# An attention stack on one core: products joined, queries evicted late by ScalarE, turns ahead of the norm, one wide bias product for the values

**Profile.** How to read it: one execution, slowest core, us unless ns; L and a number is a source line. 1 busy time by engine, 2 the same in 40 slices (tenths; PEclk the granted TensorE clock), 3 DMA queues, 4 the chain that set the end, 5 groups by cost and what they waited for, 6 DMA issues and landing times.

```text
span 2669.0 us, 72142 instructions
## 1 busy us (share of the span) xinstructions
PE 2628.8 (98%) x21760; PEld 2286.0 (86%) x21760; DVE 2270.7 (85%) x8415; ACT 2047.6 (77%) x7617; POOL 1098.5 (41%) x1540
## 2 busy tenths in 40 slices
PE   7999999999999999999999999999999999999998
PEld 6888888888888888888888888888888888888886
DVE  6888888888888888888888888888888888888887
ACT  4777777777777777777777777777777777777776
POOL 3343434343443434343434444343434344444332
PEclk9999999999999999999999999999999999999999
DMA  3010100000000101000000001010000000000000
GB/s 99 8 32 2 33 6 28 16 18 17 18 27 8 33 1 33 6 28 10 25 17 18 27 8 33 2 33 6 29 6 28 16 18 27 8 20 14 14 2 17
DMA packets 62526, 52.72 MB, mean 20 GB/s; under 512 B 20450, under 2 KB 62114, under 8 KB 62116
## 3 DMA queue, kind: packets, MB, share of 16 engines
q1 hardware_dynamic: 62116, 47.69, 6.0%
HBM read 30.89 MB, written 16.78 MB: 18 GB/s over the span
## 4 chain that ended last, share of the span: by engine, by line
PE 90%; ACT 4%; DVE 3%; issue 1%; POOL 1%; DMA 1%; SPq 0%; POOLq 0%; DVEq 0%; ACTq 0%
PE ps L532 15%; PE ps L534 13%; PE ps L533 12%; PE ps L677 12%; PE ps L711 11%; PE ps L696 10%; PE ps L718 4%; PE ps L737 3%; PE ps L612 3%; PE ps L600 2%; PE ps L632 2%; PE ps L556 2%; ACT prob L847 1%; PE ps L661 1%; PE ps L566 1%
## 5 line engine op out<-in xcount | busy, mean ns | idle before, releaser
L847 ACT ACTIVATE prob<-ps,nmax 128x256 f32<-128x256 f32 (+1 forms) x1536 | 627.2, 431 | 49.3 <-DVE nmax L1043 49.2
L1043 DVE TENSOR_REDUCE nmax<-ps 128x2 f32<-128x512 f32 (+1 forms) x768 | 397.7, 559 | 25.5 <-PE ps L677 17.4
L847 ACT ACTIVATION_READ_ACCUMULATOR prob<-ps,nmax 128x1 f32 x1536 | 327.7, 213 | 0.0
L696 PE MATMUL ps<-ident,prob 128*128 128x128 f32 (+1 forms) x2560 | 318.6, 275 | 5.0 <-ACT prob L847 4.5
L696 PEld LDWEIGHTS ps<-ident,prob 128*128 128x128 f32 (+1 forms) x2560 | 283.8, 142 | 16.8 <-ACT prob L847 9.9
L875 ACT ACTIVATE ff<-ps,cols 128x256 f32<-128x256 f32 x384 | 182.1, 474 | 145.7 <-PE ps L534 138.6
L532 PE MATMUL ps<-ln_hi,w_hi 128*128 128x256 f32 x768 | 249.6, 325 | 2.4 <-DVE ln_lo L1116 2.4
L921 POOL TENSOR_TENSOR kt_a<-kt_raw,keep_row 128x256 f32<-128x256 f32 (+1 forms) x126 | 76.7, 631 | 336.8 <-ACT keep_row L832 336.8
L534 PE MATMUL ps<-ln_hi,w_lo 128*128 128x256 f32 x768 | 215.3, 280 | 0.0
L533 PE MATMUL ps<-ln_lo,w_hi 128*128 128x256 f32 x768 | 215.1, 280 | 0.0
L862 ACT ACTIVATE ln_t<-ps,cols 128x256 f32<-128x256 f32 x384 | 209.4, 639 | 4.8 <-PE ps L737 4.8
(11 more groups left out here) (315 smaller groups left out, 9190.7 us busy)
## 6 DMA issues: line engine op xcount, KB each, us to landing
out_t<-final SPq DMA_DIRECT2D x64, 256.0 KB, 2.2
xt_a<-in_x_t SPq DMA_DIRECT2D x21, 256.0 KB
xt_b<-in_x_t SPq DMA_DIRECT2D x21, 256.0 KB
xt_c<-in_x_t SPq DMA_DIRECT2D x21, 256.0 KB
prob_t<-in_w_qkvf SPq DMA_DIRECT2D x6, 512.0 KB, 4.0
ct_a<-in_ctx_t SPq DMA_DIRECT2D x21, 77.0 KB
cn_a<-in_ctx_n SPq DMA_DIRECT2D x21, 77.0 KB
ct_b<-in_ctx_t SPq DMA_DIRECT2D x21, 77.0 KB
```

The source lines that it names most:

```text
L696: mm = pe.transpose(bank2(j)[0:n, b, s * P:(s + 1) * P], prob[:, s, j, t:t + n], ident[:])
L847: act.activation(prob[:, s, j, 0:n], bank2(2 * s + j // 2)[:, j % 2, 0:n], ACT.Exp, bias=nmax[:, s, j:j + 1], accum_out=p_sum[:, s, j:j + ...
L1043: dve.tensor_reduce(nmax[:, s, 2 * pair:2 * pair + 2], bank2(2 * s + pair)[:, :, 0:n], AX.X, ALU.max, negate=True).then_inc(max_rd, 1)
```

**Timings so far.**

- time, median of three (lowest, highest): 2672.11 us (2671.47, 2673.74)
- profiled execution, its span: 2671.12 us, 2669.0 us
- granted clock of TensorE: 0.996
- TensorE (PE) busy: 2628.8 us, 98%
- VectorE (DVE) busy: 2270.7 us, 85%
- ScalarE (ACT) busy: 2047.6 us, 77%
- GpSimd (POOL) busy: 1098.5 us, 41%
- exponentials, ScalarE L847: 1536 of 431 ns
- maxima, VectorE L1043: 768 of 559 ns
- blend, VectorE L1078: eight per unit, 275 ns
- query eviction, VectorE L1022: two per unit, 477 ns
- norm parts, VectorE: cast L1113 298 ns, subtraction L1116 433 ns, two each per unit
- bias of the values, TensorE L661: 320 of 280 ns

**Reference program.**

```python
# alignment
scores = einsum('bsd,btd->bst', x, ctx)
ti = softmax(scores) @ ctx
x = tanh(concat([x, ti], -1) @ trans_W + trans_b) + x
# three layers; q = enc, k = v = ctx in layer 0, enc afterwards
Q, K, V = relu(q @ Wq + bq), relu(k @ Wk + bk), relu(v @ Wv + bv)
scores = einsum('hbqd,hbkd->hbqk', Qh, Kh) / sqrt(64)
scores = where(key_mask == 0, NEG, scores)          # key_mask = sign(abs(sum(k)))
out = (softmax(scores) * query_mask) @ Vh + q
out = gamma * (out - mean) / (std + 1e-8) + beta
enc = leaky_relu(out @ Wff + bff, 0.2) + out
```

**Modification.** The order of the steps changes. In a period without an alignment to close: the values' two blocks are computed one after the other; the keys follow the queries directly; ScalarE evicts natural, then runs the second exponentials, then evicts values and keys, all ahead of its copies of the turned probabilities; norm follows the turns, row and mix follow norm; the two feeds come together after the mix, and back and its blend behind them and, except in the last layer, behind leak. Queries are evicted by ScalarE instead of VectorE, after row or after the alignment's turn. Natural moves to PSUM bank 7. The values' bias is written to both blocks by one product of twice the width that opens the group, where it was one product for each block that closed it.

```diff
@@ -168,10 +168,10 @@
 
 
         BANK_MIX = 2
-        BANK_NATURAL, BANK_K = 4, 4
+        BANK_K = 4
         BANK_Q, BANK_AL_SCORES = 5, 5
         BANK_V, BANK_ROW = 6, 6
-        BANK_ZT, BANK_AL_TURN = 7, 7
+        BANK_NATURAL, BANK_ZT, BANK_AL_TURN = 7, 7, 7
         BANK_FF = (7, 6)
         BANK_AL_X = 0
...
@@ -337,67 +337,60 @@
                         step("center", feed)
                     else:
                         step("values_0", attend)
+                        step("values_1", attend)
                         step("maxes_0", attend)
                         step("spread", feed)
                         step("scores_1", attend)
                         step("exps_0", attend)
-                        step("values_1", attend)
                         step("maxes_1", attend)
                         step("center", feed)
-                        step("exps_1", attend)
                     step("natural", project)
                     step("align_taken", opened_at(k - 1))
                     step("queries", project)
+                    step("keys", project)
 
                 def late():
                     step("natural_out", project)
                     if not few_keys:
+                        step("exps_1", attend)
                         step("values_out", attend)
-                        if closing is None:
-                            step("align_split", opening)
-                    step("queries_out", project)
+                        step("keep", project)
+                    step("keys_out", project)
                     if closing is not None:
                         step("centered", feed)
                     step("align_low", closing)
-                    step("turn_0", attend)
-                    step("turn_1", attend)
-                    step("turn_2", attend)
-                    step("turn_3", attend)
-                    step("keep", project)
-                    step("weights", attend)
-                    step("align_rest", closing)
+                    for j in range(HEADS):
+                        step(f"turn_{j}", attend)
                     step("norm", feed)
                     step("norm_out", feed)
+                    if few_keys:
+                        step("keep", project)
+                    step("align_rest", closing)
                     step("norm_parts", feed)
-                    step("keys", project)
+                    step("weights", attend)
                     step("row", project)
-                    step("keys_out", project)
                     step("row_out", project)
-                    if few_keys or closing is not None:
-                        step("align_split", opening)
+                    step("align_split", opening)
+                    if closing is None:
+                        step("queries_out", project)
                     step("mix", attend)
                     step("mix_out", attend)
                     if closing is not None:
                         step("normed", feed)
-                    step("align_turn", closing)
-                    step("align_turn_out", closing)
-                    step("align_out_0", closing)
-                    step("back_0", attend)
-                    step("blend_0", attend)
-                    if closing is not None:
-                        step("back_1", attend)
-                        step("blend_1", attend)
-                    step("align_out_1", closing)
-                    if k < 3:
-                        step("align_add", closing)
-                    if closing is None:
+                        step("align_turn", closing)
+                        step("align_turn_out", closing)
+                        step("queries_out", project)
+                        step("align_out_0", closing)
+                        step("back", attend)
+                        step("blend", attend)
+                        step("align_out_1", closing)
+                        if k < 3:
+                            step("align_add", closing)
+                        step("align_turned", closing)
+                    else:
                         step("align_parts", opening)
                         step("encode_first", coming)
-                    step("align_turned", closing)
                     step("feed_0", feed)
-                    if closing is None:
-                        step("back_1", attend)
-                        step("blend_1", attend)
                     if feed is not None:
                         step("row_taken", project)
                     step("feed_1", feed)
@@ -405,7 +398,15 @@
                     if closing is not None:
                         step("align_parts", opening)
                         step("encode_first", coming)
-                    step("leak", feed)
+                    through = feed is not None and feed.l == LAYERS - 1
+                    if not through:
+                        step("leak", feed)
+                    if closing is None:
+                        step("back", attend)
+                        step("blend", attend)
+                    if through:
+
+                        step("leak", feed)
                     step("encode", feed)
                     step("align_scores", opening)
...
@@ -601,7 +602,8 @@
 
             def natural(u):
 
-                pe.wait_ge(kraw_rd, u.n * DT)
+                if not isinstance(u.n, int) or u.n > 2:
+                    pe.wait_ge(u_rd, (u.n - 2) * DT)
                 if u.l == 0:
                     pe.wait_ge(x0_rd, u.b * DT + DT)
                 else:
@@ -625,7 +627,7 @@
 
             def keys(u):
 
-                pe.wait_ge(nat_rd, u.n + 1)
+                pe.wait_ge(kraw_rd, u.n * DT)
                 for m in range(DT):
                     if u.l == 0:
                         for k in range(DT):
@@ -648,18 +650,23 @@
                 mm.then_inc(row_mm, 1)
 
             def values(u, b):
-
-                pe.wait_ge(row_rd, u.n + 1)
-                if not (in_first_round(u) and u.l == 0 and u.c == 0):
-                    pe.wait_ge(u_rd, (u.n - 1) * DT)
+                if b == 0:
+
+                    pe.wait_ge(row_rd, u.n + 1)
+                    if not (in_first_round(u) and u.l == 0 and u.c == 0):
+                        pe.wait_ge(u_rd, (u.n - 1) * DT)
+                blocks = key_blocks(u.l)
                 a_hi, a_lo = (ct_hi, ct_lo) if u.l == 0 else (enc_hi, enc_lo)
-                t, n = key_blocks(u.l)[b]
+                t, n = blocks[b]
                 out = bank2(BANK_V)[0:n, b, :]
+                if b == 0:
+
+                    pe.matmul(bank2(BANK_V)[0:n, 0:len(blocks), :], ones_r[:, 0:n],
+                              bv_split[:, u.l, :].unsqueeze(1).broadcast_to([P, len(blocks), D]), start=True, stop=False)
                 for k in range(DT):
-                    three(out, a_hi[u.c][:, k, t:t + n], a_lo[u.c][:, k, t:t + n], w_hi[:, u.l, 2, k, :], w_lo[:, u.l, 2, k, :],
-                          k == 0, False)
-                mm = pe.matmul(out, ones_r[:, 0:n], bv_split[:, u.l, :], start=False, stop=True)
-                if b == len(key_blocks(u.l)) - 1:
+                    mm = three(out, a_hi[u.c][:, k, t:t + n], a_lo[u.c][:, k, t:t + n], w_hi[:, u.l, 2, k, :], w_lo[:, u.l, 2, k, :],
+                               False, k == DT - 1 and b == len(blocks) - 1)
+                if b == len(blocks) - 1:
                     mm.then_inc(v_mm, 1)
 
             def values_0(u):
...
@@ -712,17 +719,12 @@
                                            start=b == 0, stop=b == len(blocks) - 1)
                     mm.then_inc(av_mm, 1)
 
-            def back(u, m):
-                pe.wait_ge(att_rd, u.n * DT + (m + 1))
-                for s in range(ST):
-                    mm = pe.transpose(ps[:, BANK_MIX + m, s * P:(s + 1) * P], att_t[:, m, s * P:(s + 1) * P], ident[:])
-                mm.then_inc(back_mm, 1)
-
-            def back_0(u):
-                back(u, 0)
-
-            def back_1(u):
-                back(u, 1)
+            def back(u):
+                for m in range(DT):
+                    pe.wait_ge(att_rd, u.n * DT + (m + 1))
+                    for s in range(ST):
+                        mm = pe.transpose(ps[:, BANK_MIX + m, s * P:(s + 1) * P], att_t[:, m, s * P:(s + 1) * P], ident[:])
+                    mm.then_inc(back_mm, 1)
 
             def row_taken(u):
...
@@ -730,7 +732,10 @@
 
             def norm(u):
 
-                pe.wait_ge(u_rd, u.n * DT)
+                pe.wait_ge(nat_rd, u.n + 3 if not isinstance(u.n, int) else min(u.n + 3, batches * LAYERS))
+
+                if isinstance(u.n, int) and u.n + 3 > batches * LAYERS:
+                    pe.wait_ge(u_rd, u.n * DT)
                 for s in range(ST):
                     pe.wait_ge(z_rd, u.n * ST + (s + 1))
...
@@ -816,6 +821,12 @@
                 for s in range(ST):
```

(56 more changed lines are left out.)

**Estimate beforehand.** TensorE, busy 98%, was taken as the bound before, with feed_0 then waiting for a ring of about 13.95 us against 13.62. 126 periods times 0.33 us: 2672 + 42 - 4 = 2710 us, 8 in 10 between 2635 and 2740.

**Outcome.** Change in run time: +4.8%.

| | before | changed |
|---|---|---|
| time, median | 2672.93 us (2671.47 to 2674.01) | 2799.93 us (2799.46 to 2800.9) |
| ratio | | 1.0476, 95% interval 1.0458 to 1.0494 |
| span of the profiled execution | 2669.0 us | 2797.6 us |
| TensorE's granted clock | 0.996 | 0.994 |

The account below looks back on a forecast made before the run.

Parts of the forecast that it names:

- a ring closes at the feed: From one feed over exponentials, norm's eviction and subtractions to the next: about 13.95 us per period, and feed_0 waits for it.
- Its own terms, 12.87, 0.75 and 0.25 us: Ring into feed_0: factors ready about 12.9 us after the last feed began, plus keys' eviction 0.75 us and blend 0.25 us.
- the forecast summed 42: Periods without an alignment: 126 of them, each 0.33 us longer, 42 us in all.
- the subtractions at their old duration: VectorE behind the norm's eviction: one cast and two subtractions take 1.0 us as they overlap, from 298 and 433 ns.
- the periods that close an alignment: Three of nine periods per round: those of k = 3 get shorter by perhaps 4 us together; nothing counted for the others.
- the larger added term: Keys' eviction on ScalarE, ahead of turn copies and norm: two of 488 ns, overlapping to 0.75 us, added to the ring.
- the blend behind leak: Blend behind leak and ahead of the next maxima: 1.6 us pipelined, counted as 0.25 us added to the ring.
- 0.55 us of TensorE time saved per period: TensorE: joining values, queries with keys, and feeds removes three changes of kind each way, estimated at 0.55 us per period.
- The wide product itself: Values' bias product on TensorE: as many columns as the two it replaces, so given nothing.
- the forecast's way to 2603 us: Rival: ring shorter than TensorE's 13.07 us, 126 times 0.55 us come off, 2603 us; faster by over 0.2% got 0.29.
- the query eviction costs nothing on ScalarE: Query eviction moved to ScalarE fills its time behind the norm and costs nothing more.

**Why the prediction was right in its direction and wrong in its size.**

The forecast was 2710 us (2635 to 2740); the kernel takes 2799.9 us against 2672.9 us.

**The main cause.** The change takes the keys' product, 1.5 us of TensorE work, out of the stretch between the norm and the feed, and puts ScalarE's eviction of the keys ahead of the norm's. What the feed needs (the copy of the last turn, the norm's eviction, cast and two subtractions) is then ready later than the row and the mix that are left to cover it, and TensorE waits at the feed in six of nine periods, 108.7 us in all. The same move puts GpSimd's masking of the keys on top of the two subtractions. With the masking held back until they are written, the changed kernel took 2735.8 us: the clash is 64 of the 127 us. With the keys' move alone (product and eviction), the kernel before took 2772.3 us instead of 2673.3, and 2734.8 us with the masking held back as well. So the keys' new place costs by itself about as much as the clash (61 us). How that divides between the missing cover and the eviction is not shown.

**Right: a ring closes at the feed, and the feed waits for it.** A ring is a chain of waits from one feed over exponentials, norm and subtractions to the next feed. The forecast put it at 13.95 us per period where TensorE needed 13.62. (Its own terms, 12.87, 0.75 and 0.25 us, make 13.87.) Without the clash it measures 13.87 us. By the same terms the norm's eviction would begin 11.8 us after the feed, and it began 11.9 us after it (1417.19 behind 1405.29). With the masking held back, the six periods without an alignment cost 41 us, where the forecast summed 42. That it came so near is in part luck: one of the six grew by 0.72 us and another by 0.05.

**Wrong, and the step that failed in size: the subtractions at their old duration.** The forecast let the factors be ready 1.0 us after the norm's eviction ends, as before. In the changed kernel they are ready 1.54 us after it (1418.27 to 1419.81), because the masking runs against them: a subtraction measures 623 ns in the mean instead of 433, and 976 at most. The pair takes 0.54 us more in each of the six periods, and the forecast had put this clash at nothing. With the masking held back 64 us came back. The trace of before could have shown it. Before, the masking began 0.18 us behind the subtractions, and the change moved the row that starts it from behind the keys to directly behind the norm. The Trainium skill, page "SBUF — State Buffer", section "Who interferes with whom", states that a VectorE instruction with two SBUF inputs contends with a GpSimd instruction that reads SBUF. The trace agrees: the subtraction reads two tensors in SBUF, and the pair takes 1.29 us with the masking beside it and 0.75 us without; the masking grows too, from 1.43 to 1.69 us.

**Wrong: the periods that close an alignment.** The forecast let the third of them give back 4 us in all and put nothing on the other two. The third did get shorter, by 0.31 us (6.5 us in all), but the first grew by 0.79 us, and the three together cost 11 us. With the masking held back they cost 16 us.

**In part wrong: which work closes the ring.** The forecast named the keys' eviction on ScalarE as the larger added term, 0.75 us. It does stand there, 0.71 us from start to start. But with that eviction alone moved behind the norm's the kernel took 2740.2 us, no better than the 2735.8 us with the masking held back, and an ordinary period shrank only from 13.88 to 13.82 us. ScalarE began the last turn's copy at about 1416.7, and TensorE had finished that turn only at about 1416.5, as the keys' product now stands ahead of the turns. Two ways of nearly the same length run into the norm's eviction, and shortening one of them is worth little.

**Right in kind, its size open: the blend behind leak.** It was counted at 0.25 us. In the changed kernel ScalarE does wait 0.21 us for the maxima, and the first exponential begins 4.79 us after the feed (1410.08 behind 1405.29) instead of 4.69. Moved alone on the kernel before, back and blend cost 87 us (2759.9 us), since the second scores wait for the blend (44 us) and the exponentials for the maxima. The two moves, of the keys and of the blend, cost 99 and 87 us alone and 127 us together, so the losses don't add. A likely reason, not tested, is that in the full change both blocks of the values stand ahead of the second scores and give the blend time. With the keys put back alone the changed kernel took 2757.2 us: the turns then waited for the late exponentials, and the norm for natural's eviction in the periods that close an alignment.

**Wrong: 0.55 us of TensorE time saved per period.** The product after a change of kind is followed 0.20 us later instead of 0.12, and the forecast priced six changes with that (six times 0.08 is 0.48, not 0.55). The saving is lost elsewhere: before, the two back transposes between the feeds took 0.14 us from start to start and the two ahead of them 0.19; joined, the four take 0.53. From feed_0 to the scores the changed kernel needs 2.02 us, where back and feeds took 1.99. With the values joined and the wide bias product alone, the kernel before took 2673.5 us, ratio 0.9995 (0.9985 to 1.0005): 0.04 us came off an ordinary period, and a new wait at the mix, once a round, took it back. The wide product itself is worth nothing either way, as forecast: the next product begins 0.34 us after it, and 0.20 and 0.12 us after the two that it replaces. TensorE's sum in the changed period is about 13.58 us, the 14.57 us less the 0.99 us by which the stretch from mix to feed is longer than before (2.88 us against 1.88). So the gain of 0.55 us a period, on which the forecast's way to 2603 us rests, was not there.

**Not contradicted: the query eviction costs nothing on ScalarE.** With it put back on VectorE the changed kernel took 2818.1 us, 18 us more, and its ordinary periods stayed the same (14.39 us against 14.43).

What stays open is how the remaining 63 us of the changed kernel divide between the keys' product, their eviction and the blend's place. Moving the keys or the blend alone costs time on the kernel before, and putting the keys back on the changed kernel brought new waits; putting the blend back there was not tried. With the norm moved between the turns the wait merely went from the feed to the mix (56 us), and the kernel took 2770.4 us.

**What to carry to other kernels.**

When products are joined on the bottleneck engine, ask first what work stood between a producer's start and its consumer, and lay the whole tail (copy, eviction, cast, subtraction) against the work that is left there. Then look at what else starts earlier through the same move, and whether a subtraction on VectorE and work on GpSimd will then run at the same time: a distance of 0.18 us in the trace before is a warning. Price a join by start-to-start sums over the whole group, not by the gap of one product, and price a ring by all ways into it, as the second longest limits what shortening the first can give. Count the periods of every kind, also those that the change seems to leave alone.

**What the runs showed of the hardware.**

- A VectorE subtraction of two SBUF tensors (128x256) took 417 to 424 ns when GpSimd's multiplication of two SBUF tensors was kept away from it, and up to 976 ns beside it. In the changed kernel all of this falls on the second of each pair (828 ns in the mean, at most 976). The first, which begins before the multiplication does, stays at 422 ns or less. The multiplications grow too: the pair from 1.43 to 1.69 us.
- One product of 512 columns has its next product 0.34 us behind it, as much as two of 256 columns had in the kernel before (0.20 and 0.12 us). Four 128x128 transposes in a row after products took 0.53 us; in two pairs, each between products, they took 0.19 and 0.14 us. From feed_0 to the scores the two orders need 2.02 and 1.99 us.
